# Key loads of an edge maximum moved into the product stage before it, and a new layout of the values

### Which function is being tuned?

```python
for l in range(L):
    q = ((x @ Wq[l].T + bq[l]) * scaling).reshape(n, H, DH)     # H = 8 heads, DH = 64
    k = (x @ Wk[l].T).reshape(n, H, DH)
    v = (x @ Wv[l].T).reshape(n, H, DH)
    scores = jnp.einsum('ehd,ehd->eh', q[tgt], k[srcidx])
    m = jax.ops.segment_max(scores, tgt, num_segments=n)
    p = jnp.exp(scores - m[tgt])
    s = jax.ops.segment_sum(p, tgt, num_segments=n)
    w = p / (s[tgt] + 1e-16)
    agg = jax.ops.segment_sum(w[:, :, None] * v[srcidx], tgt, num_segments=n)
    attn = agg.reshape(n, D) @ Wo[l].T + bo[l]
    x = _batchnorm(x + attn, g1[l], beta1[l])
    ff = jax.nn.relu(x @ W1[l].T + b1[l]) @ W2[l].T + b2[l]
    x = _batchnorm(x + ff, g2[l], beta2[l])
```

### What was edited?

The 16 key loads are issued by SyncE in the stage of the values' product, as soon as the store of the keys has landed there; they go to buffers 1 and 2 (before: 2 and 3, in the edge maximum, on ScalarE's queue). The value stores are issued behind them, and the wait for their landing moves from the end of the product stage to the start of the edge maximum, where SyncE makes it ahead of the loads of counts and queries. The values lie in SBUF and in DRAM as token tile, head, lower half, upper half, side by side; each trip of four tiles is stored by one transfer with rows of 8 KB for each partition (before: eight transfers in pieces of 64 values). In DRAM the head was the outermost index, and is now inside the token tile, so that the attention's load of one head reads 128 values out of each row of 1024.

```diff
 def product_stage(k, pairs, value, ..., split=None, after=None, reload=(), shaped=lambda y: y):
 ...
             start_copies(k, sp, copies)
+            if reload:
+                end_copies(k, sp, copies)
+                for sem, dst, src in reload:
+                    sp.dma_start(dst, src).then_inc(sem, 16)
             if trip_store:
                 with sp.Fori(0, trips) as i:
                     sp.wait_ge(k.lo.sem, i * width + k.lo.count(RING + width))
                     for dst, src in trip_store(i):
                         sp.dma_start(dst, src).then_inc(k.aux2.sem, 16)
-                sp.wait_ge(k.aux2.sem, k.aux2.count(16 * stores))
-            end_copies(k, sp, copies)
+            if not reload:
+                if trip_store:
+                    sp.wait_ge(k.aux2.sem, k.aux2.count(16 * stores))
+                end_copies(k, sp, copies)
 ...
-                    copy(halves(i, j)[0], k.tmp[0:rows_out, j, 0:cols_out]).then_inc(k.hi.sem, 1)
+                    copy(halves(i, j)[0], shaped(k.tmp[0:rows_out, j, 0:cols_out])).then_inc(k.hi.sem, 1)
 ...
-                        pool.tensor_tensor(lo, k.tmp[0:rows_out, j, 0:cols_out], hi,
+                        pool.tensor_tensor(lo, shaped(k.tmp[0:rows_out, j, 0:cols_out]), hi,
                                            ALU.subtract).then_inc(k.lo.sem, 1)
 ...
+def edge_keys(k):
+    return [k.big[1 + a][:, :].bitcast(BF16).rearrange("p (h n) -> p h n", h=HEADS) for a in range(2)]
+
+def key_loads(k, k_dram):
+    return [(k.atg[h // 2].sem, edge_keys(k)[a][r * DH:(r + 1) * DH, h:h + 2, :],
+             k_dram[a, h * DH:(h + 2) * DH, :].rearrange("(h d) n -> d h n", d=DH))
+            for h in range(0, HEADS, 2) for a in range(2) for r in range(2)]
+
-def edge_max_stage(k, q_dram, k_dram, top):
+def edge_max_stage(k, q_dram, top):
-    keys = [k.big[2 + a][:, :].bitcast(BF16).rearrange("p (h n) -> p h n", h=HEADS) for a in range(2)]
-    w = k.big[1][:, :].bitcast(BF16)
+    keys = edge_keys(k)
+    w = k.big[3][:, :].bitcast(BF16)
 ...
-        @block.scalar
-        def _(act):
-            for h in range(0, HEADS, 2):
-                for a in range(2):
-                    for r in range(2):
-                        act.dma_start(keys[a][r * DH:(r + 1) * DH, h:h + 2, :],
-                                      k_dram[a, h * DH:(h + 2) * DH, :].rearrange("(h d) n -> d h n", d=DH)
-                                      ).then_inc(k.atg[h // 2].sem, 16)
-
         @block.sync
         def _(sp):
+            sp.wait_ge(k.aux2.sem, k.aux2.count(0))
             with sp.Fori(0, T // 2) as i:
 ...
-                sp.dma_start(vals[:, b, :, 0:2 * DH], v_dram[bass.ds(hp * 2 + b, 1), :, :, :]
-                             .rearrange("h p s d -> p (h s) d")).then_inc(s, 16)
+                sp.dma_start(vals[:, b, :, 0:2 * DH], v_dram[:, :, bass.ds(hp * 2 + b, 1), :]
+                             .rearrange("p s h d -> p (s h) d")).then_inc(s, 16)
 ...
-        v = k.TH(3)
+        v = k.big[3][:, :].bitcast(BF16).rearrange("p (t h n) -> p t h n", t=T, h=HEADS)
 
         def store_values(i):
-            return [(v_dram[:, :, bass.ds(i * RING + j, 1), (1 - a_) * DH:(2 - a_) * DH].rearrange("h p s d -> p h (s d)"),
-                     v[:, bass.ds(i * RING + j, 1), a_, :].rearrange("p s (h d) -> p (s h) d", h=HEADS))
-                    for j in range(RING) for a_ in range(2)]
-
-        product_stage(k, lambda i, j: tokens_out(x, wv, tile_of(i, j)), as_is, t_halves(v), value_on="scalar",
-                      copies=[(k_dram.rearrange("h (b p) n -> p (h b) n", p=P), kf)], trip_store=store_values)
-        edge_max_stage(k, q_dram, k_dram, top)
+            return [(v_dram[:, bass.ts(i, RING), :, :].rearrange("p s h n -> p (s h n)"),
+                     v[:, bass.ts(i, RING), :, :].rearrange("p s h n -> p (s h n)"))]
+
+        def head_halves(i, j):
+            tile = v[:, bass.ds(tile_of(i, j), 1), :, :].rearrange("p s h n -> p (s h) n")
+            return tile[:, :, DH:2 * DH], tile[:, :, 0:DH]
+
+        product_stage(k, lambda i, j: tokens_out(x, wv, tile_of(i, j)), as_is, head_halves, value_on="scalar",
+                      shaped=lambda y: y.rearrange("p (h d) -> p h d", h=HEADS), copies=[(k_dram.rearrange("h (b p) n -> p (h b) n", p=P), kf)], trip_store=store_values,
+                      reload=key_loads(k, k_dram))
+        edge_max_stage(k, q_dram, top)
 ...
-                         ("v_dram", [HEADS, P, T, 2 * DH], BF16), ("m_dram", [3, 8, N], BF16)):
+                         ("v_dram", [P, T, HEADS, 2 * DH], BF16), ("m_dram", [3, 8, N], BF16)):
```

More of the change, by code:

```diff
@@ L316, in product_stage @@
                   trips=LOOPS, turn=True, cols_out=D, pairs2=None, pre=None, copies=(), needs_copies=False,
-                  stats=None, trip_store=None, split=None, after=None):
+                  stats=None, trip_store=None, split=None, after=None, reload=(), shaped=lambda y: y):
     assert not (after and (halves or pre or value_on == "scalar"))
```

### What did one profiled run look like?

The page is one execution under the profiler, slowest core; times in us unless marked ns, Lnnn a source line. Parts: engine busy times, 40 slices in busy tenths (PEclk is TensorE's granted clock), DMA queues, the critical chain, the costliest instruction groups (busy, mean ns, idle before and its releaser), DMA issues. The chain is left out here.

```text
span 6958.2 us, 116629 instructions
## 1 busy us (share of the span) xinstructions
PE 5453.4 (78%) x33800; PEld 2742.8 (39%) x33801; DVE 4166.5 (60%) x6590; ACT 2067.7 (30%) x3613; POOL 2023.4 (29%) x1586
## 2 busy tenths in 40 slices
PE   8978498988796868877686887386878987857888
PEld 3444143444342234433223443243435864323333
DVE  7854701344336978874697887665364666463665
ACT  1141101022220069952006995112221342210221
POOL 0012212000023369943335995101212320220010
PEclk9978699988998989998898999688889588878999
DMA  0030111111124134412413441112110001111000
GB/s 35 5 139 30 48 54 37 48 56 55 42 80 100 33 85 114 102 34 72 104 38 82 111 99 37 37 41 92 36 73 8 0 0 42 46 65 55 30 23 33
DMA packets 414976, 386.42 MB, mean 56 GB/s; under 512 B 247568, under 2 KB 312784, under 8 KB 414848
## 3 DMA queue, kind: packets, MB, share of 16 engines
q1 hardware_dynamic: 410240, 368.11, 18.1%
q10 hardware_dynamic: 4608, 16.78, 1.1%
HBM read 296.54 MB, written 79.89 MB: 54 GB/s over the span
## 5 line engine op out<-in xcount | busy, mean ns | idle before, releaser
L277 PE MATMUL banks<-weights,store 128*128 128x512 bf16 (+3 forms) x7080 | 1463.2, 365 | 215.9 <-PEq L331 65.3
L277 PE MATMUL banks<-store 128*128 128x512 bf16 (+5 forms) x6496 | 1156.5, 327 | 302.2 <-DVE moments L2473 109.7
L470 POOL TENSOR_TENSOR store<-tmp,store 128x512 f32 (+1 forms) x412 | 466.9, 1136 | 2495.0 <-ACT store L446 1739.4
L277 PE MATMUL banks<-store,weights 128*128 x4368 | 994.6, 389 | 175.9 <-PEq L2799 78.8
L277 PEld LDWEIGHTS banks<-weights,store 128*128 (+1 forms) x7080 | 707.8, 104 | 953.2 <-issue 321.7
L277 PEld LDWEIGHTS banks<-store 128*128 128x128 bf16 (+3 forms) x6496 | 512.9, 101 | 897.0 <-DVE moments L2473 234.5
L2700 ACT ACTIVATE banks<-banks 128x512 f32<-128x512 f32 x1024 | 596.1, 582 | 484.6 <-PE banks L2665 483.2
L277 PEld LDWEIGHTS banks<-store,weights 128*128 128x128 bf16 x4368 | 434.8, 100 | 735.8 <-issue 237.2
L2473 DVE CUSTOM_DVE_ANT_0 store<-banks,store 128x2048 bf16<-128x2048 f32 x256 | 575.1, 2289 | 105.1 <-PE banks L277 90.7
L2603 POOL TENSOR_TENSOR store<-store 128x512 bf16<-128x512 f32 x512 | 582.4, 1159 | 87.3 <-ACT store L2711 85.4
L2681 PE MATMUL banks<-store 128*128 128x129 bf16 x4096 | 500.7, 222 | 93.9 <-POOL store L2603 81.2
(11 more groups left out here) (352 smaller groups left out, 6613.5 us busy)
## 6 DMA issues: line engine op xcount, KB each, us to landing
store<-k_dram SPq DMA_DIRECT2D x192, 256.0 KB
store<-at_dram SPq DMA_DIRECT2D x80, 512.0 KB, 4.8
store<-xn_dram SPq DMA_DIRECT2D x9, 4096.0 KB
xn_dram<-tmp SPq DMA_DIRECT2D x128, 256.0 KB, 2.0
store<-v_dram SPq DMA_DIRECT2D x64, 512.0 KB
store<-a_dram SPq DMA_DIRECT2D x48, 512.0 KB, 4.7
store<-k_dram ACTq DMA_DIRECT2D x32, 512.0 KB, 20.2
store<-q_dram SPq DMA_DIRECT2D x192, 64.0 KB
```

What stands on the lines that cost most here:

```text
L277: last = pe.matmul(out, stationary, moving, start=start and n == 0, stop=stop and n == len(pairs) - 1, skip_group_check=True)
L470: pool.tensor_tensor(lo, k.tmp[0:rows_out, j, 0:cols_out], hi, ALU.subtract).then_inc(k.lo.sem, 1)
```

### How fast was the old version?

| | |
|---|---|
| time, median of 3 runs | 6965.14 us (6960.6 to 6966.71) |
| time of the profiled execution | 6959.95 us |
| its span | 6958.2 us |
| mean granted TensorE clock | 0.887 |
| busy: TensorE, VectorE, ScalarE, GpSimd | 78%, 60%, 30%, 29% |
| DMA | 386.42 MB, mean 56 GB/s |
| the maxima (line 2473), 256 in all | 575.1 us busy, 2.289 us each |

### What happened to the run time?

About level: a run takes 0.33% less time than it did.

| | before | after |
|---|---|---|
| time, median | 6966.49 us (6960.6 to 6972.21, 8 runs) | 6945.68 us (6935.31 to 6948.89, 8 runs) |
| ratio, 95% interval | | 0.9967 (0.9957 to 0.9978) |
| span of the profiled execution | 6958.2 us | 6947.1 us |
| issue of the keys' store to the end of the first tile's maxima, first layer | 103.3 us | 92.7 us |
| the same, second layer | 103.0 us | 93.5 us |

The kernel became 20.8 us faster by the medians, 0.33%. In the first layer it runs from 2059.67 to 2162.92 before and from 2058.57 to 2151.24 after. The two stretches together became 20.0 us shorter.

A forecast was written before the change was run, and what follows sets the result against it. The prediction took transfers to bound the passage from values' product to edge maximum. Moving the key loads earlier would save 8 to 9 us per layer, about 17 us in all, giving 6948 us, range 6936 to 6962.

The forecast's parts named there:

- The store of the keys, the loads and the value stores in the order of one queue, at 420, 226 and 420 GB/s: Values' product, one queue: keys' store 10 us to 2071.5, key loads 37 us to 2110, value stores 10 us to 2121.
- 7.2 us from the opening of the edge maximum to the counts, then 7.1 us of mask: Start of the edge maximum: after the values land, counts 7.2 us, mask 7.14; first maximum near 2135, 4 us earlier.
- About 1.5 us for matmuls at the lower clock in the first tile: First tile of the edge maximum: about 1.5 us for matmuls beside eight maxima of 2.29 us, ending near 2155 against 2162.92.
- Second layer like the first, attention and product untouched: Second layer assumed to gain the same 8 to 9 us; attention's 256-byte reads counted nothing, strided halves in product cost nothing.
- The sum: From values' product into edge maximum: 8 to 9 us less per layer, about 17 us in two layers, giving 6948 us.
- The prediction's way to no gain: Value stores behind key loads run at 226 GB/s, 18.5 us; mask 8.5 us later, about 6965 us; chance of same 0.27.

### Why was the prediction right, and where its terms were off?

**The main cause.** The 16 key loads, 8.4 MB at about 220 GB/s, take some 37 us. Before, they began only when the values' product had ended and its stores had landed, and the first tile of the edge maximum waited while they ran: TensorE's first matmuls for queries, which came in 25.9 us after their issue beside the keys, and a later group for keys, 4.0 us. Now the keys come in beside the product, and the queries take 5.1 us. That did not give 37 us, because another chain takes their place: the value stores wait in the same queue for the loads, the counts wait for the stores, as they go to the buffer that the values are stored from, the mask waits for the counts, the first maximum for the mask. The end of the first tile of maxima came 10.6 us sooner in the first layer and 9.5 us in the second, 20.0 us in all, and the medians moved by 20.8 us (6966.49 to 6945.68 us). Neither part does this alone. With the key loads moved and the values still stored in 128-byte pieces the kernel took 6976.29 us against 6962.79 us, slower by 13.5 us; with the long rows alone it took 6958.0 us, not clearly different from the 6962.79 us. By the stretch from the keys' store to the end of the first tile the parts are worth +5.2 and -1.8 us per layer, together -10.0 us: the long rows pay only once the stores are on the path, and the move puts them there.

**The store of the keys, the loads and the value stores in the order of one queue, at 420, 226 and 420 GB/s.** This held. The trace after shows 421, about 220 and 429 GB/s, one after the other, and the counts, which wait for the values, are issued 63.4 us after the keys' store, where the prediction had the values land after 61.3. Its times between the steps hold some 4 us more than the bytes at these rates give (11.8 us for the store of the keys where 4.2 MB at 420 GB/s are 10), for which it names no row; the runs bear out that such time is needed, as the key loads were issued 12.9 us after the store of the keys. The queue's order is not only read from the trace: with the value stores issued from ScalarE's queue instead, the last of them 42.7 us after the keys' store where it was 43.0, the counts were issued 54.9 us after the keys' store, 8.5 us sooner, and the kernel took 6931.0 us against 6962.79 before, a ratio of 0.9949 (0.9934 to 0.9964). The Trainium skill, DMA: Bandwidth & Descriptors, Queues, rings and completion order, says that each transfer engine takes its queues in turn, packet by packet; by that rule a store in a second queue does not wait for all the loads of the first, and the trace agrees, with 265 to 315 GB/s while both ran, against about 220 for the loads alone. The same page, Issuing engines are not separate DMA queues, says that issuing from several engines only saves the time of issuing. For the bytes that holds here, as the transfer engines were full with one queue and with two (DMA share 1.00 and more while these transfers ran); for the time it does not, as the path to the mask became about 6 us shorter per layer.

**7.2 us from the opening of the edge maximum to the counts, then 7.1 us of mask.** A term of the sum that was sized wrongly. Of the 7.2 us, 6.7 lay between the issue of the counts' load (2108.40) and the mask, beside key loads; now that the queue is empty behind the stores, they are 3.6 us (2121.94 to 2125.53). The mask took its 7.1 us, and the first maximum came 74.6 us after the keys' store, forecast 75.3. That the values' later landing and the quicker counts nearly cancelled is luck.

**About 1.5 us for matmuls at the lower clock in the first tile.** This did not come. TensorE's first eight matmuls did run at the lower level (granted clock 0.50 from 2125 to 2130), 3.59 us where eight later ones take 1.90, but it did them while VectorE still waited for the mask. From 2131.50 on they ran at the higher one, and the eight maxima took 18.1 us, without a stall. Before, the tile took 24.2 us: VectorE stood 5.3 us while TensorE waited for keys and then worked at the lower level, and 0.7 us more for the next matmuls.

**Second layer like the first, attention and product untouched.** This held within a microsecond or so: 9.5 us gained in the second layer against 10.6 in the first. The halves that are now written in runs of 64 values take as long as before, 0.43 us on VectorE and 1.16 us on GpSimd for a tile. In the second layer the attention took 590.7 us in both kernels, though it now reads each head's values out of longer rows.

**The sum.** 8 to 9 us per layer and 17 us in all were forecast, 20.0 are in the traces. The difference is the lower clock that did not show (1.7 us in the first layer) and the counts that came some 3 us sooner, less some 2 us by which the values landed later. The prediction's way to no gain, value stores that go no faster than the key loads, would have needed 226 GB/s where 429 were seen. With the pieces of 128 bytes they are slower still, some 160 GB/s, and there the kernel did become slower.

### What carries over to other kernels?

Loads that are moved under an earlier stage do not vanish: whatever is issued behind them in the same queue takes their place, and the gain is the old end of the chain less the new one, not the length of the loads. So look at what stands behind a transfer in its queue, shorten that as well, or give it another queue. Take the time of a transfer from a stretch that is as crowded as the one where it will run.

### What did the runs show of the hardware?

The same 4.2 MB of values went out in about 10 us at 429 GB/s in rows of 8 KB, and in about 26 us at 157 to 178 GB/s in pieces of 128 bytes, both with the transfer engines fully busy (DMA share 1.02 to 1.53).

The key loads moved about 220 GB/s with the engines just as busy (DMA share 1.02 to 1.04), half of what the store of the keys moved, although both have rows of 4 KB. It is not that loads as such are slow: the kernel's load of its 4 MB input at the start, in rows of 2 KB to all 128 partitions, moved 399 GB/s (31 to 36 us of the trace before, DMA share 1.04). Each key load writes 64 of the 128 partitions. The Trainium skill, SBUF — State Buffer, Door 1: The DMA port swizzle, says that the bandwidth depends on how many of 16 ports the partitions reach, and that partitions 0 to 63 reach eight; the rates fit that, but no run here changed only the partitions of a load, so the cause is not shown.
